# Up weights in four pieces, loaded through ScalarE's DMA queue, with the first turned rows copied ahead of them

## The diff under test

SyncE no longer loads the up weights. ScalarE issues four loads of 256 columns each (256 KB) as the first thing it does, each with its own semaphore. The split into high and low parts is done in the same four pieces. In the order of events the first turn comes ahead of the first split; the second turn and the second split follow it, and the third and fourth splits come after the first and second up product. TensorE waits for a piece before every second up product of the first chunk.

```diff
--- before.py
+++ after.py
@@ -51,6 +51,7 @@
 TURN_B = 5
 T1_AFTER = H + G + TURN_AFTER + 1
 LAG = 3
+WU_PIECES = 4
 
 
 
@@ -144,8 +145,8 @@
     statistics("a", 0)
     normal_rows("a", 0)
     add(("warm",))
+    add(("turn", "a", 0, 0))
     add(("split", 0))
-    add(("turn", "a", 0, 0))
     add(("turn", "a", 0, 1))
     add(("split", 1))
     for c in range(NC):
@@ -163,6 +164,8 @@
             if c == 0 and i == IC - 1:
                 statistics("a", c + 1)
                 normal_rows("a", c + 1)
+            if c == 0 and i < WU_PIECES - 2:
+                add(("split", i + 2))
             if last:
                 feed(early, 1, "max0m")
         if c and not last:
@@ -391,7 +394,8 @@
 
         tile_loaded = [sem(f"tile_loaded{k}") for k in range(TC)]
         x_loaded = [sem(f"x_loaded{c}") for c in range(NC)]
-        wu_loaded, wu2_loaded, wd_loaded, wg_loaded = (sem(n) for n in ("wu_loaded", "wu2_loaded", "wd_loaded", "wg_loaded"))
+        wu_loaded = [sem(f"wu_loaded{k}") for k in range(WU_PIECES)]
+        wd_loaded, wg_loaded = sem("wd_loaded"), sem("wg_loaded")
         wp_loaded, wo_loaded, gb_loaded, need_loaded = (sem(n) for n in ("wp_loaded", "wo_loaded", "gb_loaded", "need_loaded"))
 
         consts_ready, iota_ready, masks_ready = sem("consts_ready"), sem("iota_ready"), sem("masks_ready")
@@ -448,7 +452,8 @@
             t, g, kt = STEPS[e]
             return kt >= CORES * t
 
-        SPLIT_FFN = 3
+        SPLIT_FFN = WU_PIECES + 1
+        UW = I // WU_PIECES
         STACK = 16 * 3 * KC
 
         def shared_free(event):
@@ -509,10 +514,6 @@
 
             for k in range(TC):
                 sp.dma_start(x_tile(0, k), x_in[k * P:(k + 1) * P, :]).then_inc(tile_loaded[k], 16)
-            half = I // 2
-            for k, loaded in enumerate((wu_loaded, wu2_loaded)):
-                sp.dma_start(raw_u[:, :, k * half:(k + 1) * half],
-                             up_w.rearrange("(c p) n -> p c n", p=P)[:, :, k * half:(k + 1) * half]).then_inc(loaded, 16)
             sp.dma_start(raw_g[:, :, 0:D], expert_w.rearrange("(c p) n -> p c n", p=P)).then_inc(wg_loaded, 16)
             sp.dma_start(raw_g[:, :, D:YW], gate_w.rearrange("(c p) n -> p c n", p=P)).then_inc(wg_loaded, 16)
             sp.dma_start(wd[:], down_w.rearrange("(c p) n -> p c n", p=P)).then_inc(wd_loaded, 16)
@@ -669,13 +670,16 @@
                 act.wait_ge(turned, n + 1)
                 nc.scalar.copy(xT[c % 2][0][:, :, OWN * h:OWN * h + OWN], ps[:, event[3], :].rearrange("p (k n) -> p k n", k=KC)).then_inc(xT_hi, 1)
 
+            for k, loaded in enumerate(wu_loaded):
+                act.dma_start(raw_u[:, :, k * UW:(k + 1) * UW],
+                              up_w.rearrange("(c p) n -> p c n", p=P)[:, :, k * UW:(k + 1) * UW]).then_inc(loaded, 16)
             act.wait_ge(eps_ready, 1)
             nc.scalar.activation(scratch[:], eps_t[:], ACT.Sqrt).then_inc(act_own, 1)
             for event in ORDER:
                 kind, *what = event
                 if kind == "split":
-                    cols = slice(what[0] * I // 2, (what[0] + 1) * I // 2)
-                    weight_hi(wu[0][:, :, cols], raw_u[:, :, cols], (wu_loaded, wu2_loaded)[what[0]], 16)
+                    cols = slice(what[0] * UW, (what[0] + 1) * UW)
+                    weight_hi(wu[0][:, :, cols], raw_u[:, :, cols], wu_loaded[what[0]], 16)
                 elif kind == "split_qkv":
                     m = what[0] - 1
                     weight_hi(wp[m][0][:], raw_w[:, m], wp_loaded, 48)
@@ -835,9 +839,9 @@
             for event in ORDER:
                 kind, *what = event
                 if kind == "split":
-                    cols = slice(what[0] * I // 2, (what[0] + 1) * I // 2)
+                    cols = slice(what[0] * UW, (what[0] + 1) * UW)
                     weight_lo(wu[1][:, :, cols], raw_u[:, :, cols], wu[0][:, :, cols], what[0] + 1)
-                    if what[0]:
+                    if what[0] == 1:
                         nc.vector.memset(ones[:], 0.0).then_inc(ones_ready, 1)
                         v_.wait_ge(ones_ready, 1)
                         nc.vector.memset(ones[0:NSH], 1.0).then_inc(ones_ready, 1)
@@ -859,7 +863,7 @@
                     c, i = what
                     u = IC * c + i
                     if c == 0 and i == 2:
-                        weight_lo(wg[1], raw_g[:], wg[0], 3)
+                        weight_lo(wg[1], raw_g[:], wg[0], SPLIT_FFN)
                     if c == 0 and i == 3:
                         v_.wait_ge(gb_loaded, 32)
                         nc.vector.tensor_scalar(gam[:], gam[:], 0.5, None, ALU.mult).then_inc(gb_ready, 1)
@@ -1023,9 +1027,9 @@
                     u = IC * c + i
                     if i == 0:
                         turned_rows(c)
-                    if c == 0 and i % 4 == 0:
-                        pe.wait_ge(w_hi, 1 + i // 4)
-                        pe.wait_ge(w_lo, 1 + i // 4)
+                    if c == 0 and i % (IC // WU_PIECES) == 0:
+                        pe.wait_ge(w_hi, 1 + i * WU_PIECES // IC)
+                        pe.wait_ge(w_lo, 1 + i * WU_PIECES // IC)
                     if c == OWNC and i < 2:
 
                         pe.wait_ge(max1_free, len(MAX1))
@@ -1039,8 +1043,8 @@
                     xt = xT[c % 2]
                     if v == 0:
 
-                        pe.wait_ge(w_hi, 3)
-                        pe.wait_ge(w_lo, 3)
+                        pe.wait_ge(w_hi, SPLIT_FFN)
+                        pe.wait_ge(w_lo, SPLIT_FFN)
                     wait(ring_free(MOE_RING, event))
                     product(ps[:, bank_of(event), 0:YW], lambda a, k: xt[a][:, k, P * j:P * j + P], lambda b, k: wg[b][:, k, :],
                             range(KC)).then_inc(moe_done, 1)
```

## What the kernel has to compute

```python
def ffn(h):                      # h: 2048 x 256
    scale = top_k(h @ gate_w, 2)[0].sum(-1, keepdims=True)      # gate_w 256 x 8
    y = square(relu(h @ up_w)) @ down_w + (h @ expert_w) * scale  # up_w 256 x 1024, down_w 1024 x 256
    return layernorm(y) * gamma + beta

x = x + 0.5 * ffn(layernorm(x))
x = x + attention(layernorm(x)) @ Wo.T      # causal, 16 heads of 16
x = x + 0.5 * ffn(layernorm(x))
```

## The kernel as it stood

| | us |
|---|---|
| kernel before, median of 3 runs | 313.95 (312.7 to 314.24) |
| the profiled execution: its own time | 315.86 |
| the profiled execution: span of the slowest core (core 6) | 314.0 |
| spans of cores 0 to 7 | 312.3, 311.2, 310.9, 305.4, 310.1, 309.7, 314.0, 310.8 |
| busy in core 6: PE / PEld / DVE / ACT / POOL | 268.7 / 203.5 / 168.9 / 138.2 / 33.2 |
| chain that ended last, by engine | PE 65%, DVE 11%, DMA 10%, SPq 5%, issue 5%, ACT 3%, POOL 1% |
| chain by line, the load of the up weights | DMA raw_u<-in_up_w 2% |

### One profiled run, no edit

One profiled execution on the slowest core, in us unless ns is written; L12 is line 12 of the kernel. 1 busy time (PEld: TensorE's weight loads), 2 busy tenths in 40 slices (PEclk: granted clock), 3 DMA queues, 4 the chain that ended last, 5 costly groups with the idle time before them and its releaser, 6 DMA issues.

```text
span 314.0 us, 5767 instructions; the slowest of 8 cores (305.4 to 314.0 us)
## 1 busy us (share of the span) xinstructions
PE 268.7 (86%) x2227; PEld 203.5 (65%) x2244; DVE 168.9 (54%) x451; ACT 138.2 (44%) x296; POOL 33.2 (11%) x77
## 2 busy tenths in 40 slices
PE   6499999999999999999498585697969989994894
PEld 6378988788887886676376463354535545552793
DVE  4617666376844778666478630787975700003014
ACT  2366329733387223650012354143435577773341
POOL 1021000060002300034001402000110000000100
PEclk9789999999999999999869669599989999996598
DMA  6970002082987781001106598682000000000000
GB/s 109 310 217 2 1 0 70 0 193 52 110 116 122 157 111 24 0 16 41 24 0 122 139 107 140 118 98 53 2 0 2 4 2 2 2 4 0 0 3 33
DMA packets 22872, 19.69 MB, mean 63 GB/s; under 512 B 6076, under 2 KB 22204, under 8 KB 22844
## 3 DMA queue, kind: packets, MB, share of 16 engines
q1 hardware_dynamic: 22844, 19.31, 32.7%
HBM read 13.38 MB, written 3.80 MB: 55 GB/s over the span
## 4 chain that ended last, share of the span: by engine, by line
PE 65%; DVE 11%; DMA 10%; SPq 5%; issue 5%; ACT 3%; POOL 1%; DVEq 0%; ACTq 0%; POOLq 0%
PE ps L997 24%; PE ps L1059 17%; PE ps L1162 8%; DMA Q<-mrow 6%; PE ps L1147 5%; SPq L541 5%; PE ps L1119 4%; DVE ps L832 4%; DMA raw_u<-in_up_w 2%; PE ps L1143 2%; PE ps L989 2%; DVE stat L800 1%; PE ps L1102 1%; PE ps L1183 1%; DMA k_parts_d<-parts 1%
## 5 line engine op out<-in xcount | busy, mean ns | idle before, releaser
L755 ACT ACTIVATE pr<-ps 128x512 f32<-128x512 f32 (+3 forms) x96 | 46.9, 493 | 42.5 <-PE ps L1147 40.2
L997 PE MATMUL ps<-xT,wall 128*128 128x512 f32 (+1 forms) x240 | 60.3, 409 | 5.7 <-DVE xT L827 3.9
L1059 PE MATMUL ps<-wd,hT 128*128 128x256 f32 x256 | 61.6, 388 | 0.1
L997 PEld LDWEIGHTS ps<-xT,wall 128*128 128x128 f32 x240 | 45.9, 213 | 15.1 <-issue 4.1
L1059 PEld LDWEIGHTS ps<-wd,hT 128*128 128x128 f32 x256 | 48.4, 195 | 6.1
L832 DVE CUSTOM_DVE_ANT_0 ps<-ps,mask 128x512 f32<-128x512 f32 (+1 forms) x48 | 41.1, 883 | 6.4 <-PE ps L1119 5.3
L1162 PE MATMUL ps<-pr,V 128*17 128x128 f32 (+6 forms) x768 | 35.1, 256 | 3.8 <-ACT sums L766 1.9
L1147 PE MATMUL ps<-Q,K 128*128 128x128 bf16 (+6 forms) x384 | 34.1, 211 | 2.1 <-DMA Q<-mrow 2.1
L703 ACT ACTIVATE relu<-ps 128x512 f32<-128x512 f32 (+1 forms) x40 | 22.2, 555 | 20.0 <-PE ps L997 19.5
L1147 PEld LDWEIGHTS ps<-Q,K 128*128 128x128 bf16 x384 | 22.6, 101 | 11.8 <-issue 3.6
L717 ACT ACTIVATE sd<-mv,eps_t 128x1 f32<-128x1 f32 x18 | 5.3, 295 | 51.5 <-DVE mv L891 51.5
(11 more groups left out here) (93 smaller groups left out, 316.9 us busy)
## 6 DMA issues: line engine op xcount, KB each, us to landing
k_parts_d<-parts SPq DMA_DIRECT2D x8, 384.0 KB, 4.5
K<-k_parts_d SPq DMA_DIRECT2D x8, 384.0 KB
K<-ones SPq DMA_DIRECT2D x4, 512.0 KB, 5.8
K<-k_parts_d SPq DMA_DIRECT2D x8, 256.0 KB
raw_u<-in_up_w SPq DMA_DIRECT2D x2, 512.0 KB, 7.6
wd<-in_down_w SPq DMA_DIRECT2D x1, 1024.0 KB, 10.3
x<-in_x SPq DMA_DIRECT2D x2, 512.0 KB, 11.1
K<-k_parts_d SPq DMA_DIRECT2D x8, 128.0 KB
```

The costliest lines, as they stand in the source:

```text
L755: nc.scalar.activation(pr[:, e % NPR, :, q0:P], ps[:, bank_of(event), :].rearrange("p (j q) -> p j q", j=G)[:, :, q0:P], ACT.Exp, scale=SC ...
L997: mm = nc.tensor.matmul(dst, lhs(a, k), rhs(b, k), start=(n == 0), stop=(n == 3 * len(chunks) - 1))
L1059: mm = nc.tensor.matmul(ps[:, 4 + Y_RING[ring] % 2, 0:D], hid[:, i, P * j:P * j + P], wd[:, i, :], start=(i == 0), stop=(i == IC - 1))
```

## Forecast, written ahead of the run

It took the chain through the first half of the up weights to bound the first 13 us. Gaining 2.0 us, less 0.7 for delayed rows, left 1.3: 313.95 - 1.3, a little more, gave 312.4 us, range 309.8 to 315.2.

## Measured

Change in run time: +0.95%.

| | before | changed |
|---|---|---|
| median, us | 314.1 (4 runs) | 316.61 (316.14 to 316.86, 4 runs) |
| ratio, 95% interval | | 1.0095 (1.0075 to 1.0115) |
| profiled execution: span of the slowest core | 314.0 (core 6) | 315.0 (core 7) |
| last row tile: start of its statistics, median of the 8 cores | 5.8 | 9.35 |
| transposes start, median of the 8 cores | 8.7 | 12.2 |

The kernel is slower by 0.95%, 3 us. Nearly all of it is there before the first up product: that product starts 2.8 us later, and what follows it keeps about that distance (3.0 us at the expert product).

The account below looks back on a forecast made before the run.

Parts of the forecast that it names:

- What sets the start: First 13 us: the chain runs through the first half of the up weights, landing at 9.7; first up product at 13.3.
- The delay of the rows: Kernel start: weights share the DMA engines with the four row tiles, whose last statistics end at 5.9; 0.7 us later, estimated.
- The named rival: Kernel start: 1 MB of weights ahead of or between row tiles, last tile 3 us later, 315.1 us; slower by over 0.5%: 0.12.
- The gain of the quarters and the order: Before the first up product: VectorE does remainder, piece, remainder from about 9.5, products start at 11.3; 2.0 us gained.
- The sum: Whole kernel: 313.95 - 1.3, a little more for cores whose low clock ends earlier, giving 312.4 us.
- The clock: First products: clock at 0.50 while they run; a shorter idle stretch may shorten that, expected mostly unchanged.
- The passing on: After the first products: TensorE busy throughout the next 25 us, so the gain is passed on, somewhat blurred by the granted clock.

## Review

### Why the prediction was wrong

It forecast 312.4 us, about 1.5 us of gain; 316.61 were measured, 1.4 us above the highest time it allowed and on the slower side.

**Main cause.** ScalarE's four loads of up weights, 1 MB, were issued at the same moment as the four tiles of rows, 512 KB, and shared the DMA engines with them. The last tile became usable 3.5 us later (9.35 against 5.8 us, median of the cores), and nothing on the path can begin without it: mean and variance of the chunk, then the root, the normalised rows, the transposes. With that alone undone, the same quarters in the same new order issued by SyncE behind the tiles, the tiles came back to 6.0 us and the kernel took 312.5 us, 0.42% under the kernel before. With that alone done, two halves issued early by ScalarE in the old order, it took 317.13 us, 1.08% over. With ScalarE's four loads kept on its queue but held back until the last tile was in, the tiles were usable at 5.9 us in the median; so it is the moment of issue that delays them, not the use of a second queue.

The DMA rows of the slowest core of each profiled execution, window 1.5 to 9 us, show what was divided (queue: packets, MB, share of the 16 engines; then a load's KB and its median us from issue to landing). Before, core 6:

```profile
DMA packets 903, 1.17 MB, mean 156 GB/s; under 512 B 76, under 2 KB 588, under 8 KB 903
...
q1 hardware_dynamic: 903, 1.17, 81.6%
...
x<-in_x SPq DMA_DIRECT2D x3, 128.0 KB, 3.4
```

After, core 7; q10 carries ScalarE's loads:

```profile
DMA packets 1279, 1.21 MB, mean 162 GB/s; under 512 B 93, under 2 KB 1279, under 8 KB 1279
...
q10 hardware_dynamic: 783, 0.76, 51.9%
q1 hardware_dynamic: 496, 0.45, 22.1%
...
x<-in_x SPq DMA_DIRECT2D x3, 128.0 KB, 8.0
```

The row tiles took 8.0 us from issue to landing where they had taken 3.4. Core 7 is the slowest core and the extreme one: it moved no more than core 6 had before, 162 GB/s against 156, and 0.76 of its 1.21 MB were weights. The seven other cores moved 206 to 235 GB/s in this window, where before the change all eight had moved 141 to 191. Core 4 after, whose last tile came at 9.3 us, near the median:

```profile
DMA packets 1790, 1.66 MB, mean 221 GB/s; under 512 B 174, under 2 KB 1790, under 8 KB 1790
...
q10 hardware_dynamic: 1051, 1.02, 56.4%
q1 hardware_dynamic: 739, 0.64, 34.4%
```

So more bytes moved in this stretch, but the rows, which are needed first, came later. When the statistics of the last tile started, 0.98 to 1.05 MB of ScalarE's 1.05 MB had moved on every core: the last tile came in behind nearly all of the weights.

The Trainium skill says in "DMA: Bandwidth & Descriptors", section "Issuing engines are not separate DMA queues", that loads started by different engines run on the same 16 DMA engines and interleave, and that a second issuer saves only sequencer time. The trace agrees that they interleave: on every core both queues moved packets in this window. It does not show the same rate for one queue and two: the same quarters on SyncE's queue, behind the rows, gave 137 to 192 GB/s in this window. Why the rate rose isn't shown; the weights were also issued 2 us earlier. In "Queues, rings and completion order" the same page of the Trainium skill has each DMA engine take turns between its queues, a packet at a time. Here ScalarE's queue got 56 to 61% of the packets on the eight cores, 783 against 496 in core 7, at about 0.95 KB each. Whether SyncE's queue had packets waiting all that time isn't shown, so the turns themselves are not shown either.

Point by point:

- *What sets the start.* The prediction read the chain rightly: before the change the first up product waited for the first half of the weights, landed at 9.7 us on the slowest core. The change took that wait away: in the changed kernel's slowest core no cast of a quarter waits for its load.
- *The delay of the rows: the step that failed.* It put 0.7 us on "the weights now share the DMA engines with the four row tiles". It was 3.5 us, five times as much. The estimate stood on no row. The rows for it were in the trace before: 156 GB/s from 1.5 to 9 us is far below the 348 GB/s of 8 to 12 us in the same core, and a row tile took 3.4 us from issue to landing. If the rows had to give half of that rate to other loads, they would take as long again, 3.4 us more. That is an estimate from the 3.4 us of the trace before; the rate did not stay the same in fact, nor was it shared in halves.
- *The named rival.* The prediction's way to the slower side was this mechanism, with a last tile 3 us later and a time of 315.1 us. The delay was nearly right, but the 3 us came from 1 MB at 350 GB/s, which no core averaged in this stretch, so in part that was luck. The time was 1.5 us short, because it took 2.0 us off for the smaller pieces and the new order, and counted nothing for transposes at half clock.
- *The gain of the quarters and the order.* Forecast at 2.0 us with the rows on time; the run with the loads on SyncE shows 1.0 us at the first product. About 0.5 us of the difference is the choice of core. The sum used core 6, where 5.0 us lay between the start of the transposes and the first product; in the median of the cores it was 4.4. Another 0.3 us are steps that it left out: with the loads on SyncE that stretch takes 3.3 us on every core, where the sum has 3.0 (8.34 to 11.3). In core 0 of that run the first remainder starts 1.3 us after the transposes, behind their first half (0.7 us) and ScalarE's copy (0.59 us), and then follow remainder, piece, remainder at 0.6 each. The last 0.2 us are the rows, usable at 6.0 us against 5.8.
- *The sum again with measured terms.* 13.1 before, less 1.0 for quarters and order, plus 3.4 for the rows (statistics at 9.35, against 6.0 with SyncE issuing the quarters), plus 0.5 for the way from the transposes to the first product, which takes 3.76 us instead of 3.3: 16.0, as measured.
- *The clock.* It was expected mostly unchanged. It fell earlier. TensorE idled longer for the rows, 6.32 us ahead of the transposes in core 7, and they met the lower level of 1.2 GHz (0.50), where before they had run at 8.3 us at the full 2.4. The busy time by window shows it, PE first and the granted clock third from the end; core 6 before, 8 to 12 us, then core 7 after, 10 to 14 us:

```profile
8.00:12.00 4.00, 1.09 (x8) 0.86 (x8) 1.51 (x3) 2.30 (x4) 0.00 (x0) 0.97 1.05 348
```

```profile
10.00:14.00 4.00, 0.30 (x2) 0.30 (x3) 2.41 (x11) 0.30 (x1) 0.00 (x0) 0.50 1.10 332
```

So the transposes ran at half clock, 1.97 us for eight instead of 1.09 (on seven of the eight cores, 1.68 on the eighth); that is the 0.5 us of the line above.
- *The passing on.* Borne out but for one run. A shift of the first product becomes a shift of the end: +2.8 us gave +3.0 (the changed kernel), -1.0 gave -1.3 (quarters on SyncE), +4.0 gave +3.4 (halves on ScalarE). With ScalarE waiting for the last tile before it issues, which held it for 6 us, it was +6.8 and +6.2. With only the first quarter issued early by ScalarE, +0.6 gave +2.2 (1.1 to 3.2), which is off that line.

Not settled: why the rows' queue gets less than half of the packets, why more bytes moved with two queues, whether the same weights issued ahead of the rows on SyncE's own queue would delay them as much, why the delay hits some cores harder (the tiles of cores 6 and 7 came at 11 us, those of the others at 8.9 to 9.6), and whether the lower rate of the first 8 us comes from the memory, which all 8 cores read at once.

### What to carry to other kernels

A load that isn't needed first must not be issued beside the one that is: here a second DMA queue gave its own bytes an earlier start and made the other queue's, the rows, land later. Before moving a load forward, read the rate of that stretch in the trace and price the loads that are already in flight there; here 1 MB moved 2 us forward cost the rows 3.5 us. Put the order of need into one queue (here rows, then the first quarter of the weights), and keep the gain of small first pieces and the new order: 1.3 us (0.1 to 2.5) with SyncE issuing. The kernel before waited for the weights, and the quarters shorten that wait. With ScalarE issuing early the rows were last, and from the transposes to the first product halves in the old order took 3.4 us and quarters in the new order 3.76, both with transposes of 1.97 us: the quarters gained nothing there.

### What the runs showed of the hardware

An issuing engine can be held by the DMAs it issues. Four loads of 256 KB took ScalarE 2.02 us to issue at the start of the kernel, about 0.5 us each, and 5.97 us when they were issued at 6.07 us beside a busy queue of SyncE. ScalarE did nothing else in that time; its square root ran 6.6 us after the statistics were done, and the kernel took 320.43 us.

At the start of this kernel, where all 8 cores load at once, a core's loads run slowly: 141 to 191 GB/s from 1.5 to 9 us before the change, against 317 to 367 GB/s on seven cores from 8 to 12 us (222 on the eighth).
